# Exchanging the contents of two PSUM banks and reordering half of the attention matmuls in three cross-attention stages

### Which function is being tuned?

```
q = x Wq + bq;  k = ctx Wk + bk;  v = ctx Wv + bv      # split in 16 heads of 8
s = q k^T                                              # 128 x 77 per head
A0: s = where(causal, s, -1e9)                         # scaled by 8^-0.5
A1: s = where(mask, -inf, s * weights)                 # scaled by 8^-0.5
A2: s = where(keymask == 0, -1e20, s)                  # scaled by 128^-0.5
p = softmax(s);  att = p v                             # back to 128 x 128
A0: x = layernorm(att + x)
A1, A2: x = layernorm(att Wo + bo + x)
```

### Which lines change?

The tiles of the two banks are exchanged. Queries, transposed x and the back-transposed attention now share bank 6, and the attention sums, the transposed output and the output projection share bank 7. TensorE's step is put in another order: the second half of `attend` for batch b-1 comes first, the first half of `attend` for batch b last, and the second block of exponentials is transposed before the query projection and the transpose of x instead of behind them. ScalarE's order follows: in A1 the centring and the copy of the second block come before the query and x copies, in A0 and A2 the first half of the exponentials does. VectorE's reciprocal no longer waits for the output projection.

```diff
--- before.py
+++ after.py
@@ -487,8 +487,8 @@
         K_COL, V_COL = QC, QC
         out_bank = bank[6]
         att_bank = bank[7]
-        Q_COL, X_COL = 2 * T, 3 * T
-        OT_COL, O_COL, BACK_COL = 0, T, 2 * T
+        Q_COL, X_COL, BACK_COL = 0, T, 2 * T
+        OT_COL, O_COL = 2 * T, 3 * T
 
         def by_head(ap):
             return ap.rearrange("p (h k) -> p h k", k=C)
@@ -609,11 +609,11 @@
 
             def transpose_x(b):
                 pe.wait_ge(X_loaded.sem(b), X_loaded.count(ph, b))
-                nc.tensor.transpose(att_bank[:, X_COL:X_COL + T], x_s[b.par][:], ident[:]).then_inc(xT_made.sem(b), 1)
+                nc.tensor.transpose(out_bank[:, X_COL:X_COL + T], x_s[b.par][:], ident[:]).then_inc(xT_made.sem(b), 1)
 
             def project_queries(b):
                 pe.wait_ge(xT_kept.sem(b), xT_kept.count(ph, b))
-                nc.tensor.matmul(att_bank[:, Q_COL:Q_COL + T], w["wq"][:], xT_s[b.par][:], start=True, stop=True).then_inc(q_made.sem(b), 1)
+                nc.tensor.matmul(out_bank[:, Q_COL:Q_COL + T], w["wq"][:], xT_s[b.par][:], start=True, stop=True).then_inc(q_made.sem(b), 1)
 
             def project_keys(b):
                 pe.wait_ge(ctx_loaded.sem(b), ctx_loaded.count(ph, b))
@@ -666,16 +666,15 @@
                     mm = nc.tensor.transpose(two[0:C, h * T:(h + 1) * T], p_s[b.par][:, head * C:(head + 1) * C], ident[:])
                 mm.then_inc(pT_made.sem(b), 1)
 
-            def attend(b, k, columns=None):
+            def attend(b, k):
                 pe.wait_ge(pT_kept.sem(b), pT_kept.count(ph, b, k))
                 if k == 0:
                     pe.wait_ge(v_kept.sem(b), v_kept.count(ph, b))
 
                     if (b + -1).exists:
                         pe.wait_ge(att_kept.sem(b + -1), att_kept.count(ph, b + -1))
-
-                    if columns:
-                        pe.wait_ge(xT_kept.sem(columns), xT_kept.count(ph, columns))
+                    if ph != "A0" and (b + -2).exists:
+                        pe.wait_ge(sum_made.sem(b + -2), sum_made.count(ph, b + -2))
                 for j in range(2):
                     for i in range(4):
                         first = (4 * k + i) * VPAIR + 32 * j
@@ -684,42 +683,38 @@
                                               pT_s[k][:, h * T:(h + 1) * T], start=(j == 0), stop=(j == 1))
                 mm.then_inc(att_made.sem(b), 1)
 
-            def back(b):
+            def back(b, columns):
                 pe.wait_ge(att_kept.sem(b), att_kept.count(ph, b))
 
-                if (b + -1).exists:
-                    if ph == "A0":
-                        pe.wait_ge(o_made.sem(b + -1), o_made.count(ph, b + -1))
-                    else:
-                        pe.wait_ge(oT_kept.sem(b + -1), oT_kept.count(ph, b + -1))
+                if columns:
+                    pe.wait_ge(xT_kept.sem(columns), xT_kept.count(ph, columns))
                 for c in range(2):
                     col = BACK_COL + c * T
                     mm = nc.tensor.transpose(out_bank[:, col:col + T], att_s[b.par][:, c * T:(c + 1) * T], ident[:])
                 mm.then_inc(back_made.sem(b), 1)
 
-            def transpose_o(b):
+            def transpose_o(b, attending):
                 pe.wait_ge(o_made.sem(b), o_made.count(ph, b))
 
-                if (b + -1).exists:
+                if not attending:
                     pe.wait_ge(sum_made.sem(b + -1), sum_made.count(ph, b + -1))
-                nc.tensor.transpose(out_bank[:, OT_COL:OT_COL + T], o_s[b.par][:], ident[:]).then_inc(oT_made.sem(b), 1)
+                nc.tensor.transpose(att_bank[:, OT_COL:OT_COL + T], o_s[b.par][:], ident[:]).then_inc(oT_made.sem(b), 1)
 
             def project_out(b):
                 pe.wait_ge(oT_kept.sem(b), oT_kept.count(ph, b))
-                nc.tensor.matmul(out_bank[:, O_COL:O_COL + D], oT_s[b.par][:], w["wo"][:], start=True, stop=True).then_inc(proj_made.sem(b), 1)
+                nc.tensor.matmul(att_bank[:, O_COL:O_COL + D], oT_s[b.par][:], w["wo"][:], start=True, stop=True).then_inc(proj_made.sem(b), 1)
 
             def step(b, has):
                 if has(1):
                     scores(b + 1)
                 if has(-1):
-                    attend(b + -1, 0, b + 2 if has(2) else None)
                     attend(b + -1, 1)
                 if has(-2) and ph != "A0":
-                    transpose_o(b + -2)
+                    transpose_o(b + -2, has(1))
                 if has(0):
                     transpose_p(b, 0)
                 if has(-1):
-                    back(b + -1)
+                    back(b + -1, b + 2 if has(2) else None)
                 if has(-2) and ph != "A0":
                     project_out(b + -2)
 
@@ -729,16 +724,21 @@
                     project_keys(b + 2)
                 if has(1):
                     project_values(b + 1)
-                if has(3) and not has(2):
+                if has(0):
+                    transpose_p(b, 1)
+
+                if has(-1):
+                    pe.wait_ge(o_made.sem(b + -1), o_made.count(ph, b + -1))
+                elif has(3) and not has(2):
                     out_banks_left(b + 3)
                 if has(2):
                     project_queries(b + 2)
                 if has(3):
                     transpose_x(b + 3)
-                if has(0):
-                    transpose_p(b, 1)
                 if has(2) and ph == "A0":
                     mask_early(b + 2, b + 1 if has(1) else None)
+                if has(0):
+                    attend(b, 0)
             drive(pe, NB, step, reach=REACH)
 
         def cross_scalar(act, ph):
@@ -773,7 +773,7 @@
             def keep_xT(b):
                 act.wait_ge(xT_made.sem(b), xT_made.count(ph, b))
                 wait_earlier(act, q_made, ph, b, 2)
-                nc.scalar.activation(xT_s[b.par][:], att_bank[:, X_COL:X_COL + T], ACT.Copy).then_inc(xT_kept.sem(b), 1)
+                nc.scalar.activation(xT_s[b.par][:], out_bank[:, X_COL:X_COL + T], ACT.Copy).then_inc(xT_kept.sem(b), 1)
 
             def keep_q(b, columns):
                 act.wait_ge(q_made.sem(b), q_made.count(ph, b))
@@ -781,7 +781,7 @@
                 if columns:
                     act.wait_ge(xT_made.sem(columns), xT_made.count(ph, columns))
                 wait_earlier(act, s_made, ph, b, 2)
-                src = att_bank[:, Q_COL:Q_COL + T]
+                src = out_bank[:, Q_COL:Q_COL + T]
                 if ph == "A2":
                     nc.scalar.activation(qT_s[b.par][:], src, ACT.Copy).then_inc(q_kept.sem(b), 1)
                 else:
@@ -803,6 +803,8 @@
             def keep_att(b):
                 act.wait_ge(att_made.sem(b), att_made.count(ph, b, 1))
 
+                if ph != "A0" and (b + -1).exists:
+                    act.wait_ge(oT_made.sem(b + -1), oT_made.count(ph, b + -1))
                 wait_earlier(act, back_made, ph, b, 2)
                 nc.scalar.activation(att_s[b.par][:], att_bank[:, 0:2 * T], ACT.Copy).then_inc(att_kept.sem(b), 1)
 
@@ -810,7 +812,7 @@
                 act.wait_ge(oT_made.sem(b), oT_made.count(ph, b))
                 if (b + -2).exists:
                     act.wait_ge(proj_made.sem(b + -2), proj_made.count(ph, b + -2))
-                nc.scalar.activation(oT_s[b.par][:], out_bank[:, OT_COL:OT_COL + T], ACT.Copy).then_inc(oT_kept.sem(b), 1)
+                nc.scalar.activation(oT_s[b.par][:], att_bank[:, OT_COL:OT_COL + T], ACT.Copy).then_inc(oT_kept.sem(b), 1)
 
             def step(b, has):
                 weighted = ph == "A1"
@@ -824,17 +826,20 @@
                     keep_pT(b, 0)
                 if has(2):
                     block_keys(b + 2) if weighted else keep_k(b + 2)
-                if has(1) and not weighted:
-                    keep_v(b + 1)
+                if weighted:
+                    if has(-3):
+                        centre(b + -3)
+                    if has(0):
+                        keep_pT(b, 1)
+                else:
+                    if has(1):
+                        keep_v(b + 1)
+                        exps(b + 1, 0)
                 if has(2):
                     keep_q(b + 2, b + 3 if has(3) else None)
                 if has(3):
                     keep_xT(b + 3)
-                if has(-3) and weighted:
-                    centre(b + -3)
-                if has(1) and not weighted:
-                    exps(b + 1, 0)
-                if has(0):
+                if has(0) and not weighted:
                     keep_pT(b, 1)
                 if has(1):
                     exps(b + 1, 0 if weighted else 1)
@@ -900,9 +905,6 @@
 
             def invert(b):
                 dve.wait_ge(back_made.sem(b), back_made.count(ph, b))
-
-                if ph != "A0" and (b + -1).exists:
-                    dve.wait_ge(proj_made.sem(b + -1), proj_made.count(ph, b + -1))
                 nc.vector.reciprocal(rden_s[b.par][:].unsqueeze(2), raw[:, :, DH:DH + 1]).then_inc(den_inverted.sem(b), 1)
 
```

(2 more changed lines are left out.)

### Where does the old version spend its time?

One profiled execution on the slowest core, in us unless ns is written; L12 is line 12 of the kernel. 1 busy time (PEld: TensorE's weight loads), 2 busy tenths in 40 slices (PEclk: granted clock), 3 DMA queues, 4 the chain that ended last, 5 costly groups with the idle time before them and its releaser, 6 DMA issues.

```text
span 2566.4 us, 83369 instructions
## 1 busy us (share of the span) xinstructions
PE 2321.9 (90%) x26926; PEld 1811.0 (71%) x26926; DVE 1886.7 (74%) x4003; ACT 1499.2 (58%) x3407; POOL 1556.9 (61%) x2438
## 2 busy tenths in 40 slices
PE   7999998988888878888887988999999999999899
PEld 5666667966666656666666876777777777777687
DVE  4777772159999974666665667888888888888566
ACT  4777775569998975667775533444444444444333
POOL 2565554139999982555555776666666666666332
PEclk9999999989999997999999999999999999999999
DMA  4111111245555531211111223333333333333111
GB/s 123 41 39 39 39 40 54 69 136 163 162 162 160 161 105 39 44 43 43 43 44 39 66 59 91 96 93 95 97 97 94 94 94 94 94 94 95 47 58 53
DMA packets 443043, 211.78 MB, mean 83 GB/s; under 512 B 206400, under 2 KB 433856, under 8 KB 442816
## 3 DMA queue, kind: packets, MB, share of 16 engines
q1 hardware_dynamic: 442944, 210.51, 31.0%
HBM read 113.36 MB, written 29.88 MB: 56 GB/s over the span
## 4 chain that ended last, share of the span: by engine, by line
PE 60%; POOL 15%; DVE 11%; issue 9%; DMA 2%; ACT 1%; SPq 1%; POOLq 1%; DVEq 0%; ACTq 0%
PE bank L1436 9%; PE bank L1396 9%; PE bank L666 5%; POOL sb_region L993 5%; PE bank L683 5%; PE bank L1133 4%; PE bank L1464 4%; PE bank L648 4%; DVE sb_max L853 4%; PE bank L1147 3%; PE bank L1446 3%; PE bank L1422 3%; POOL sb_mean_shift L1014 2%; DVE sb_region L858 2%; POOL sb_var L1003 2%
## 5 line engine op out<-in xcount | busy, mean ns | idle before, releaser
L666 PE MATMUL bank<-sb_ident,sb_region 128*77 128x128 f32 x3072 | 413.3, 278 | 57.4 <-ACT sb_pT L754 53.7
L754 ACT ACTIVATE sb_pT<-bank 77x1024 f32<-77x1024 f32 x384 | 391.6, 1020 | 81.5 <-PE bank L666 80.6
L666 PEld LDWEIGHTS bank<-sb_ident,sb_region 128*77 128x77 f32 x3072 | 348.6, 151 | 111.8 <-issue 107.8
L1526 ACT ACTIVATE sb_l<-sb_l 128x640 f32<-128x640 f32 x128 | 94.5, 738 | 384.2 <-DVE sb_l L1574 384.2
L853 DVE TENSOR_REDUCE sb_max<-bank 128x8 f32<-128x616 f32 x256 | 203.5, 795 | 139.7 <-PE bank L648 73.8
L749 ACT ACTIVATE sb_region<-sb_region 128x616 f32<-128x616 f32 x384 | 276.8, 721 | 25.9 <-POOL sb_region L993 25.9
L1647 POOL TENSOR_TENSOR sb_pn<-sb_l,sb_r_all 128x512 f32<-128x512 f32 x128 | 134.5, 1050 | 231.8 <-DVE sb_r_all L1584 225.1
L1396 PE MATMUL bank<-sb_region,sb_wqkv 128*128 128x128 f32 x2048 | 253.9, 278 | 1.7 <-DVE sb_region L1562 0.9
L1436 PE MATMUL bank<-sb_wvo,sb_region 128*64 128x512 f32 x1024 | 248.0, 605 | 0.0
L1396 PEld LDWEIGHTS bank<-sb_region,sb_wqkv 128*128 128x128 f32 x2048 | 242.2, 194 | 4.1 <-DVE sb_region L1562 1.5
L648 PE MATMUL bank<-sb_region,sb_qT 32*128 32x308 f32 x1536 | 157.4, 479 | 89.6 <-DVE sb_keybias L896 58.5
(11 more groups left out here) (183 smaller groups left out, 5616.8 us busy)
## 6 DMA issues: line engine op xcount, KB each, us to landing
sb_region<-in_side SPq DMA_DIRECT2D x64, 616.0 KB, 3.8
sb_pT<-sb_region SPq DMA_DIRECT2D x512, 64.0 KB, 2.1
sb_kF<-sb_region SPq DMA_DIRECT2D x512, 64.0 KB, 2.1
scratch_after_A<-sb_y SPq DMA_DIRECT2D x256, 64.0 KB, 1.7
sb_fx<-scratch_after_A SPq DMA_DIRECT2D x96, 128.0 KB, 2.1
sb_mask<-in_mask SPq DMA_DIRECT2D x64, 154.0 KB, 2.3
sb_x<-scratch_after_F SPq DMA_DIRECT2D x128, 64.0 KB, 1.9
sb_ctx<-in_ctxT SPq DMA_DIRECT2D x192, 38.5 KB, 1.8
```

What stands on the lines that cost most here:

```text
L666: mm = nc.tensor.transpose(two[0:C, h * T:(h + 1) * T], p_s[b.par][:, head * C:(head + 1) * C], ident[:])
L754: nc.scalar.activation(pT_s[k][:], two[0:C, :], ACT.Copy).then_inc(pT_kept.sem(b), 1)
```

### How long did it take before?

| | |
|---|---|
| median of 3 runs | 2568.19 us (2567.88 to 2572.59) |
| profiled execution: its own time, its span | 2568.19 us, 2566.4 us |
| busy over the span: TensorE, VectorE, ScalarE, GpSimd | 90%, 74%, 58%, 61% |
| 200 to 300 us (in A0): PE, DVE, ACT, POOL busy | 92.4, 72.3, 73.3, 60.4 us of 100 |
| 700 to 800 us (in A1) | 83.5, 93.7, 90.2, 93.2 us of 100 |
| 1000 to 1100 us (in A2) | 85.0, 68.0, 70.3, 53.2 us of 100 |
| granted TensorE clock, mean of the execution | 0.982 of full |

### What was predicted before the run?

TensorE was taken as nearly full in the first stage, GpSimd and VectorE over 90% busy in the second, waits for the output projection in the third; +18 - 35 + 13 = -4 us gave 2564 us, range 2536 to 2592 us.

### What happened to the run time?

Slower: a run takes 0.79% more time than it did.

The changed kernel takes 2587.24 us (median of 3 runs, 2586.65 to 2593.78) against 2568.19 us: ratio 1.0079, 95% interval 1.0054 to 1.0102. It is slower by 19 us. The profiled execution took 2593.18 us, with a span of 2591.4 us and a mean granted clock of 0.98, as before.

A forecast was written before the change was run, and what follows sets the result against it.

The forecast's parts named there:

- First stage, forecast +18 us: First cross-attention stage: moving two products behind the second block's transposes adds net 0.3 us a step, times 64 about +18 us.
- the two moved products: First stage, TensorE: query projection and x transpose, about 0.50 us, move behind the transposes; the wait grows from 0.33 to 0.83 us.
- 0.2 us back: First stage: perhaps 0.2 us a step comes back to TensorE from waits for VectorE.
- Third stage, forecast -35 us: Third cross-attention stage: the bank exchange removes the reciprocal's wait for the output projection, -0.55 us a step, times 64 about -35 us.
- a step of 6.45 us: Third stage: length of a step before the change, taken as 200/31 us.
- the whole 0.95 us: Third stage: without the reciprocal's wait for the output projection, the step would fall from 6.45 to 5.5 us.
- The uncovered copy: Third stage: the uncovered copy gives back 0.45 us a step, so the step becomes about 5.9 us.
- Second stage, forecast +13 us: Second cross-attention stage: query copy behind the centring and a 1.0 us copy costs +0.2 us a step, times 64 about +13 us.
- two steps of slack absorb most: Second stage: scores start over 1 us later, but two steps of slack absorb most, leaving +0.2 us a step.
- the exchange buys nothing in this stage: Second stage: GpSimd and VectorE are over 90% busy, so the bank exchange gains nothing.
- The way to the other side: Strongest slower case: second stage +0.5 us a step through GpSimd and VectorE, third gains only 0.4 us; about 2592 us; slower 0.33.

### Why was the prediction wrong?

**The outcome and its main cause.** The change made the kernel 19 us slower (2587.24 against 2568.19 us), where -4 us was forecast. The cause is two of its new orders, which cost more than the rest of it gains: TensorE projects queries and transposes x behind the second block of transposed exponentials, and in the second cross-attention stage ScalarE copies queries behind the centring and a 1.0 us copy. With both undone and the rest of the change kept, the kernel took 2534.12 us, 53 us less than the changed kernel. The rest gains: with the bank exchange alone, all orders as before, the kernel took 2549.96 us, 19.5 us less than the kernel before beside it (2569.44 us), and the split of the attention matmuls, with ScalarE's earlier exponentials in the first and third stage, took off another 16 us.

**First stage, forecast +18 us: the sum held, one term inside it did not.** The prediction said that the two moved products had covered a round trip through ScalarE, and that 0.3 us a step would show. The step went from 5.94 to 6.21 us and the stage grew by 18.6 us. The round trip from the start of ScalarE's copy to the second block's transposes stayed at 1.17 us. With the products put back ahead of the block the step was 5.95 us. The forecast got there as +0.5 us and 0.2 us back, with TensorE's wait for the copy growing to 0.83 us; the trace shows that wait as 0.38 us, as the key projection now starts later and the last product ahead of the wait counts as longer. The 0.2 us back was a guess that no run splits off, so that the sum came out within 1 us is partly luck.

**Third stage, forecast -35 us: right direction, three terms mis-sized.** The stage gained 23.2 us, its step 0.40 us (6.34 to 5.94 us). The prediction took a step of 6.45 us from a count of 31 waits in 200 us; first and last starts over 29 steps give 6.34 us. A count of events in a window is uncertain by one event, here 3% of a step. It then let the exchange take off the whole 0.95 us that engines waited. With the exchange alone the step fell by 0.35 us: the reciprocal stopped waiting for the output projection, but waited for the back transposes just ahead of it, 0.67 us a step in place of 0.9. Only with the split of the attention matmuls did that wait fall to 0.24 us, and with the queries put back the step was 5.65 us, 0.69 us less than before. The uncovered copy gives back 0.29 us (5.65 to 5.94 us), forecast as 0.45. The step after, forecast as 5.9 us (these terms add up to 5.95), thus came out near because its errors cancelled. The prediction gave the split no part in the gain; without it, the exchange and the late queries would, by these steps, have left almost nothing (an estimate: 0.35 less 0.29 us).

**Second stage, forecast +13 us: the step that failed and turned the sign.** The prediction saw the query copy fall behind the centring and the second block's copy and the scores start over 1 us later, and then let "two steps of slack absorb most", at +0.2 us a step. The step grew by 0.47 us, from 6.33 to 6.80 us, and the stage by 29.5 us. There were no steps of slack: the delay stands in a ring that closes within one step. ScalarE's exponentials, copies and key copies run nearly back to back from the copy of the attention sums at 703.63 us to the end of the query copy at 708.45; then scores, half of the attention matmuls and a transpose on TensorE release the next copy of the attention sums at 710.31, 6.68 us a turn. The two moved instructions added 1.28 us to a turn that had been 6.31 us. What took up 0.9 us of that was the ring's own rows: ScalarE's exponentials, which had waited for GpSimd, followed at once (0.48 us), half of the attention matmuls had left the place behind the scores (0.30 us), and the scores followed the query copy sooner (0.13 us).

The prediction looked for the loop in GpSimd and VectorE because they were over 90% busy; after the change they are 82 and 91% busy, VectorE waits for the scores and GpSimd for VectorE. It also had GpSimd feed the copy behind which the queries stand, but in the changed kernel the centring starts right behind the key copies (706.78 us), 1.3 us after the work of GpSimd that it needs ended, and the copy right behind the centring. Undoing ScalarE's order alone gave back 14.3 of the 29.5 us (step 6.55 us); undoing TensorE's order too brought the step to 6.42 us. So, undone in this sequence, ScalarE's order is 0.25 us a step, TensorE's place for the queries 0.13 us, and 0.09 us stays without a tested cause. The shares aren't fixed prices: put alone into the kernel before, ScalarE's order cost 1.40 us a step. That the exchange buys nothing in this stage was right (6.33 us alone).

The Trainium skill's page "PSUM — Partial Sum Buffer", section "Engine vs sequencer instructions", says that ScalarE's queue is a strict FIFO. By that rule a copy moved behind a 1.0 us copy starts behind it even when its own input is ready; the trace agrees, with the inputs of the query copy ready on TensorE at 707.23 us and the copy itself starting at 708.07, behind the one that started at 707.16.

The same page of the Trainium skill, section "PSUM bank collisions raise a hardware error", asks for semaphores by bank and quadrant, or more simply by bank, and not by address, and the kernel's waits are by bank: tiles in disjoint columns wait for one another. No run here shows a collision; what the runs show is the price of sharing a bank badly, 0.35 us a step of the third stage while the output projection shared the reciprocal's bank.

**The way to the other side, named as 2592 us**, came within 5 us of the measured time, in part by luck. It had +0.5 us a step in the second stage, against 0.47 measured, but on a loop through GpSimd and VectorE, where the runs show one through ScalarE and TensorE. The third stage gained as little as that case assumed (0.40 us), while the first stage lost what the main forecast had.

### What carries over to other kernels?

When an in-order engine's list is rearranged, follow the moved instruction once round, through every engine, back to the same instruction one step later, and add the turn: slack measured on the busiest engines says nothing of a ring that runs through a less busy one. A product that covers a round trip through another engine should stay where the round trip is; here its place was worth 0.26 to 0.29 us a step in two stages. A wait that is removed uncovers the next one, so look how close behind it stands: the reciprocal's wait for the projection, 0.9 us, gave way to one of 0.67 us for the back transposes when the exchange stood alone. A change made of a bank exchange and new orders is best timed in parts: the exchange alone gained 19.5 us while the whole lost 19.

### What did the runs show of the hardware?

The granted clock of TensorE fell inside the second stage in one run, where it stayed full in the others. With ScalarE's new order put alone into the kernel before, TensorE waited 1.7 us on average (at most 1.9) ahead of the scores in each step of the second stage and was granted 0.87 of the full clock from 700 to 800 us, with matmuls that took 1.94 us in one step and 1.08 us in another: stretches at the lower level, 1.2 GHz, between others at 2.4 GHz. The turn from 707.48 to 714.57 us had 1.00, the next, 9.71 us long, 0.65. In the changed kernel TensorE waited 0.87 us on average at the same place and kept 1.00. The step measured 7.73 us where a turn with full-speed matmuls was 7.09 us, so up to 0.64 us a step is left for the clock; the two weren't separated further.

VectorE's key bias took 325 ns (median) in the kernel before and 194 ns in the changed one and with the exchange alone, with the same shapes. Its cause wasn't looked into.
